# Two unread products taken out ahead of the height and width sums of each image

## The chip, the cores and the metric

The kernel runs on one core of a Trainium2 chip. The metric is the device time of one execution in microseconds (us). TensorE multiplies matrices and writes its results into the eight banks of the accumulation memory (`ps`, 512 fp32 columns each); VectorE (DVE in the profile), ScalarE (ACT) and GpSimd (POOL) do the elementwise work; SyncE (SP) starts most transfers. The profile shows TensorE as two rows: PE for the products and PEld for the loads of their weights, which may run beside the products ahead of them.

## The reference, cut to what matters

The reference is a chain of four layers on 8 images of 16 x 16 positions and 192 channels: two attention layers with relative position terms (L0 in windows of 14 x 14, with an MLP; L1 over the whole image), a causal attention with a mixture of experts, and a plain attention with a second mixture. The change touches the position terms of L0 and L1 alone:

```
Rh = rel_pos_h[coords]; Rw = rel_pos_w[coords]
rel_h = einsum('bhwc,hkc->bhwk', r_q, Rh)
rel_w = einsum('bhwc,wkc->bhwk', r_q, Rw)
attn  = attn + rel_h[..., :, None] + rel_w[..., None, :]
```

For each row (or column) of the image the queries of its 16 positions are multiplied with a table that belongs to that row. The kernel calls the results height and width sums, and keeps them in `relt`, from where they enter the scores as one more product.

## The kernel before, in words

**Stages.** The kernel has a first part (the layers L0, L1 and L2, until about 950 us), the routed expert tiles (until about 1100 us) and a last part (L3 and L4). The first part works on two images at a time (im 0 and 1) in four turns. In it the attention of one image runs together with the steps before the attention of the other one: projections, normalisation, queries, keys and values.

**What sets the order.** On each engine the order of the work is written out by hand, as a string of letters in the classes `TensorOrder`, `VectorOrder` and `ScalarOrder`. `play` walks along such a string. `S` is one token of scores (for a unit of two heads: front scores, whose maximum VectorE takes, and back scores, to which ScalarE applies the exponential), `T` turns the maxima over, `V` is a value product, `W` one unread product (`fill`), and `c` or `n` is the next step of the other image. These strings are the same in both kernels; `fill`'s other calls stay as well.

**The place of the change.** `qkv_a` (from line 778) is TensorE's side of queries, keys, position sums and values for one image of L0 or L1. Its steps, each one letter `c` or `n` of the strings:

- queries 0 and 1 into bank 6 and query 2 and key 0 into bank 7;
- keys 1 and 2 into bank 6 (`k12_mm`), which ScalarE copies out (`kz`, line 1242, `k12_ready`);
- the first half of the position sums, into bank 7, once VectorE has taken query 2 and key 0 out of it (`q2k0_ready`);
- the second half, into bank 6, once ScalarE has taken the keys out of it (`k12_ready`);
- the value rows (`value_rows`), into bank 7, once VectorE has copied the first half out of it (`half_kept`).

Each half is 32 products of 128 rows by 32 columns with 48 moving columns (line 817). In the trace each fp32 product is two instructions, so a half shows as 64, and a `fill` (128 x 128 weights, 256 moving columns) as two. VectorE copies each half twice into `relt` (line 1811, position_sums at 1647 ff.): by row and, where the head's part is a width sum, turned. After the second half it gives `strips_ready`, for which the first scores of that image wait.

**Five kinds of place.** There are 16 such stages (4 turns, 2 images, L0 and L1), and so 32 halves:

- *start*: L0, image 0 of turn 0, before any attention runs (19 to 23 us);
- *between values*: L0, image 0 of turns 1 to 3 (from 247, 481 and 713 us), with a `V` between the halves;
- *between scores*: L0, image 1, in turn 0 (from 43 us) and in turns 1 to 3 (from 285, 519 and 751 us), with scores between the halves;
- *before values*: L1, image 0 (from 117, 351, 583 and 818 us), the halves one behind the other, then a `V`;
- *at the end*: L1, image 1 (from 164, 398, 630 and 865 us), the halves one behind the other, then the value rows at once.

Of the kernel before, what the change touches and what calls it, by code (L numbers as in the profile page):

```python
# [33 lines left out]
NTOK = HH * WW  # L34
# [305 lines left out]
def program(nc, a, out, per):  # L340

    with ExitStack() as ctx:
# [135 lines left out]
        ps = ctx.enter_context(nc.psum_tensor("ps", [128, 8, 512], F32))  # L478
# [105 lines left out]
        def _(pe):  # L584
            plans = TensorOrder
            def mm(o, w, m, start=True, stop=True):
                return pe.matmul(o, w, m, start=start, stop=stop)  # L587

            def fill(o):

                mm(o.rearrange("p (f k) -> p f k", f=2), ident[:, :], ident[:, :].unsqueeze(1).to_broadcast([128, 2, 128]))
# [174 lines left out]
            def quad_b(l, xi, s, bank, at):  # L766
                for c in range(2):
                    last = mm(ps[:, bank, at:at + NTOK], wts[l.name][:, c, s * 128:(s + 1) * 128], xi[:, c, :],
                              c == 0, c == 1)
                return last  # L770

            def value_rows(l, xi, bank):
                for i in range(2):
                    for c in range(2):
                        last = mm(ps[:, bank, i * D:(i + 1) * D], xi[:, c, i * 128:(i + 1) * 128],
                                  wts[l.name][:, c, l.values_at:l.values_at + D], c == 0, c == 1)
                return last

            def qkv_a(q, l, im):

                xi = xt[:, :, im * NTOK:(im + 1) * NTOK]
                xk = xp if l.pad else xi
                if l.dense:
                    quad_b(l, xi, 0, 6, 0)
                    quad_b(l, xi, 1, 6, NTOK).then_inc(*q.adds("q_mm"))
                    yield
                    quad_b(l, xi, 2, 7, 0)
                    quad_b(l, xi, 3, 7, NTOK).then_inc(*q.adds("k_mm"))
                    yield
                    pe.wait_ge(*q.next("q_ready"))  # L790
                    value_rows(l, xi, 6).then_inc(*q.adds("v_mm"))
                    yield
                    pe.wait_ge(*q.next("k_ready"))
                    return
                quad_b(l, xi, 0, 6, 0)
                quad_b(l, xi, 1, 6, NTOK).then_inc(*q.adds("q01_mm"))
                yield
                quad_b(l, xi, 2, 7, 0)
                quad_b(l, xk, 3, 7, NTOK).then_inc(*q.adds("q2k0_mm"))
                yield  # L800
                pe.wait_ge(*q.next("q01_ready"))
                quad_b(l, xk, 4, 6, 0)
                quad_b(l, xk, 5, 6, NTOK).then_inc(*q.adds("k12_mm"))
                yield
                rwt = relw[l.name]
                if l.pad:
                    pe.wait_ge(ld_rel, 16 * len(loads_rel))
                qi = (qn if l.pad else qt[:, im]).rearrange("p s (h w) -> p s h w", h=HH)
                for half in range(2):
                    pe.wait_ge(*q.next("k12_ready" if half else "q2k0_ready"))  # L810
                    fill(ps[:, 7 - half, 0:NTOK])
                    o = ps[:, 7 - half, 0:QUADS * 128].rearrange("p (s h w) -> p s h w", s=QUADS, h=8)
                    for k in range(8):
                        at = 8 * half + k
                        for j in range(QH):
                            r = slice(32 * j, 32 * j + 32)
                            last = pe.matmul(o[r, :, k, :], rwt[:, at % l.rel, r], qi[:, :, at, :],  # L817
                                             start=k == 0, stop=True, skip_group_check=True)
                    last.then_inc(*q.adds("rel_mm"))
                    yield  # L820
                pe.wait_ge(*q.next("half_kept"))
                value_rows(l, xk, 7).then_inc(*q.adds("v_mm"))
                yield

            def first_a(q, im):

                yield
                yield
                if q.starting and not im:
                    for _ in range(3):  # L830
                        fill(ps[:, 4, NTOK:T])
                if q.starting and im:
                    pe.wait_ge(*q.next("v_ready"))
                pe.wait_ge(*q.next("n_rows"))
                rows_in = 2 * (1 - im)
                for c in range(2):
                    for i in range(2):
                        last = pe.transpose(ps[0:CH + 1, 6 + c, i * 128:(i + 1) * 128],
                                            xn[:, rows_in + i, c * CH:c * CH + CH + 1], ident[:, :])
                last.then_inc(*q.adds("n_turned"))  # L840
                yield
                if q.starting and not im:
                    for _ in range(4):
                        fill(ps[:, 4, NTOK:T])
                pe.wait_ge(*q.next("n_xt0"))
                pe.wait_ge(*q.next("n_xt1"))
                if q.starting and not im:
                    pe.wait_ge(ld_qkv, 16 * (len(loads_qkv) + len(loads_keys)))
                yield from qkv_a(q, L0, im)
# [47 lines left out]
            def chain_a1(q, im):  # L897
# [44 lines left out]
                pe.wait_ge(*q.next("xt0_ready"))  # L942
                pe.wait_ge(*q.next("xt1_ready"))
                yield from qkv_a(q, L1, im)

            def chain_a2(q, im):

                yield from back(q, im, "after qkv")
                yield from project(q, L1, im)
                yield from normed(q)  # L950
                flip(q, xn, im)
                yield
                pe.wait_ge(*q.next("xt_ready"))
                yield from qkv_a(q, L2, im)
# [1521 lines left out]
```

## Time and profile before

| | |
|---|---|
| time of three runs | 1616.38, 1617.57, 1619.2 us; median 1617.57 us |
| the profiled execution | 1618.84 us, of which its span (first to last instruction) 1616.9 us |
| mean granted TensorE clock over the span | 0.993 of full speed |
| PE busy | 1465.9 us (91%) in 15946 instructions |
| PEld busy | 1134.0 us (70%) |
| DVE busy | 766.8 us (47%) |
| ACT busy | 538.0 us (33%) |
| POOL busy | 152.3 us (9%) |
| chain that ended last, by engine | PE 78%, DVE 14%, ACT 5%, issue 2%, DMA 1% |

The chain that ended last is followed back from the last instruction: at each step to what released it, or else to the instruction ahead of it on its engine. Its shares say whose work the span consists of. A row of the timeline gives start, length, engine, line, output and inputs with partitions x columns, the count, and in brackets how long the engine had been idle and what ended that; "issue" means that nothing in the profile was waited for.

### The profile page before, as it was taken

The page shows a single profiled execution, that of the slowest core. Times are in us where ns is not written, and L with a number is a line of the kernel's source. Part 1 is how long each engine was busy: PE and PEld are TensorE (multiplying, and loading weights), DVE is VectorE, ACT ScalarE, POOL GpSimd, SP SyncE. Part 2 cuts the span into 40 slices and gives each one's busy share as a digit, 9 for nine tenths or more (in the row PEclk, how much of TensorE's full clock was granted, in tenths as well). Part 3 has the DMA queues.
Part 4 walks back from the last instruction along what each step waited for, and adds up shares of the span by engine and source line. Part 5 has one row for each costly group of instructions (what it writes and reads, how often), then busy time and mean ns, then how long its engine had stood idle before and what let it go on. Part 6 is the DMA issues. An engine that isn't in the chain of part 4 may idle for free.

```text
span 1616.9 us, 36613 instructions
## 1 busy us (share of the span) xinstructions
PE 1465.9 (91%) x15946; PEld 1134.0 (70%) x15946; DVE 766.8 (47%) x1918; ACT 538.0 (33%) x829; POOL 152.3 (9%) x189
## 2 busy tenths in 40 slices
PE   7898999899899899988998989999999899899887
PEld 5677667677676677666776679986666667667566
DVE  5433455433545343364534434134654654654553
ACT  1243332333332333323332331123343343343342
POOL 1000001000000000000022101022120120110000
PEclk9999999999999999999999999999999999999999
DMA  9500000000000000000000436741000000000000
GB/s 314 231 2 1 2 1 2 2 2 2 1 2 2 1 2 1 1 2 2 2 21 23 133 90 201 204 139 54 1 20 11 2 21 1 11 1 1 11 1 11
DMA packets 28723, 61.92 MB, mean 38 GB/s; under 512 B 4490, under 2 KB 20845, under 8 KB 26932
## 3 DMA queue, kind: packets, MB, share of 16 engines
q1 hardware_dynamic: 19762, 48.70, 9.5%
q0 software_dynamic: 3072, 6.30, 1.3%
q10 hardware_dynamic: 5730, 4.58, 0.9%
q8 instruction: 127, 2.08, 0.5%
q14 instruction: 32, 0.25, 0.1%
HBM read 37.74 MB, written 21.82 MB: 37 GB/s over the span
## 4 chain that ended last, share of the span: by engine, by line
PE 78%; DVE 14%; ACT 5%; issue 2%; DMA 1%; POOL 0%; SPq 0%; DVEq 0%
PE ps L587 66%; DVE neg L1728 5%; ACT ring L1211 3%; PE ps L704 2%; PE ps L618 2%; PE ps L762 2%; PE ps L817 2%; PE ps L659 1%; PE ps L1033 1%; PE ps L647 1%; DVE negp L1720 1%; DVE neg L1726 1%; DVE qm L1741 1%; PE ps L1056 1%; DVE moms L1791 1%
## 5 line engine op out<-in xcount | busy, mean ns | idle before, releaser
L1211 ACT ACTIVATE ring<-ps 128x1024 f32<-128x1024 f32 (+1 forms) x240 | 231.0, 980 | 374.2 <-PE ps L587 310.9
L1728 DVE TENSOR_REDUCE neg<-ps 128x4 f32<-128x1024 f32 x192 | 234.7, 1224 | 226.0 <-PE ps L587 225.9
L587 PE MATMUL ps<-kz,qt 32*128 32x256 f32 x1152 | 159.0, 399 | 44.3 <-DVE neg L1728 22.0
L587 PE MATMUL ps<-qm,kz 32*128 32x256 f32 x1152 | 150.7, 403 | 6.8 <-ACT pkp L1211 4.4
L587 PEld LDWEIGHTS ps<-kz,qt 32*128 32x128 f32 x1152 | 89.8, 184 | 80.3 <-DVE neg L1728 40.5
L1496 POOL TENSOR_TENSOR rstds<-ves,nhalf 128x2 f32<-128x2 f32 x56 | 39.3, 702 | 974.0 <-DVE ves L1798 974.0
L587 PE MATMUL ps<-rw,relt 32*128 32x256 f32 (+1 forms) x864 | 117.4, 372 | 0.7 <-ACT xt L1254 0.7
L587 PE MATMUL ps<-ident 128*128 128x256 f32 x332 | 105.4, 412 | 8.5 <-DMA halves<-in_halves 7.9
L587 PE MATMUL ps<-ring,v 128*32 128x256 f32 (+1 forms) x1536 | 100.6, 374 | 11.5 <-ACT ring L1211 11.5
L587 PE MATMUL ps<-xt,lw 97*128 97x256 f32 x416 | 97.6, 385 | 3.3 <-ACT xt L1327 2.1
L587 PEld LDWEIGHTS ps<-qm,kz 32*128 32x128 f32 x1152 | 83.8, 185 | 22.8 <-issue 8.9
L587 PE MATMUL ps<-relt,rw 32*128 32x256 f32 x768 | 97.1, 379 | 0.0
L1254 ACT ACTIVATE xt<-ps 97x512 f32<-97x512 f32 x72 | 42.9, 596 | 143.7 <-PE ps L762 143.5
L587 PEld LDWEIGHTS ps<-xt,lw 97*128 97x128 f32 x416 | 76.0, 190 | 20.6 <-ACT xt L1327 5.0
L587 PEld LDWEIGHTS ps<-rw,relt 32*128 32x128 f32 (+1 forms) x864 | 80.7, 187 | 7.4 <-issue 3.2
L587 PE MATMUL ps<-ring,rw 96*128 96x128 f32 x624 | 76.2, 275 | 0.4 <-DVE ring L2267 0.4
L587 PEld LDWEIGHTS ps<-ident 128*128 128x128 f32 x332 | 55.7, 197 | 25.8 <-issue 12.3
L587 PEld LDWEIGHTS ps<-ring,rw 96*128 96x128 f32 x624 | 72.8, 192 | 0.7 <-issue 0.6
L587 PEld LDWEIGHTS ps<-ring,v 128*32 128x32 f32 x1536 | 39.4, 110 | 46.0 <-ACT ring L1211 16.9
L587 PEld LDWEIGHTS ps<-relt,rw 32*128 32x128 f32 x768 | 63.3, 188 | 2.5
L587 PE MATMUL ps<-lw 32*128 32x256 f32 x384 | 54.4, 399 | 10.4 <-DVE neg L1728 4.1
L1720 DVE TENSOR_REDUCE negp<-ps 128x2 f32<-128x392 f32 x48 | 26.6, 562 | 76.6 <-PE ps L587 76.6
(286 smaller groups left out, 2615.4 us busy)
## 6 DMA issues: line engine op xcount, KB each, us to landing
rw<-in_moe SPq DMA_DIRECT2D x39, 384.0 KB, 3.6
rows_by_expert<-late SPq DMA_DIRECT2D x8, 1536.0 KB, 21.2
rw<-rows_by_expert SPq DMA_DIRECT2D x39, 96.0 KB, 3.0
rows_by_expert<-zone ACTq DMA_DIRECT2D x39, 96.0 KB, 3.7
lw<-in_moe SPq DMA_DIRECT2D x1, 1920.0 KB
out<-xall SPq DMA_DIRECT2D x4, 384.0 KB, 2.6
fc<-in_fc SPq DMA_DIRECT2D x2, 576.0 KB
xall<-in_x SPq DMA_DIRECT2D x1, 1152.0 KB, 18.4
```

The source lines that it names most:

```text
L587: return pe.matmul(o, w, m, start=start, stop=stop)
L618: last = pe.matmul(ps[:, b + j, half * 128:half * 256 + 128], qb[r, im, l.rows_of[s], hs], kb[r, im, s, 0:128 + 128 * half], start=False, ...
L647: last = pe.matmul(ps[:, b + j, half * NTOK:NTOK + half * 128], kb[r, im, s, hs], qm[r, s, half * 128:NTOK], start=False, stop=True, skip_ ...
L659: pe.matmul(o, w[:, :], m[:, :].unsqueeze(1).to_broadcast([128, 2, 128]), start=True, stop=False, skip_group_check=True)
L704: last = pe.transpose(ps[:, 5, half * 128:half * 128 + 128], neg[:, l.noted[s], half, :], ident[:, :])
L762: last = pe.transpose(ps[0:CH + 1, 6 + c, i * 128:(i + 1) * 128], z[:, 2 * im + i, c * CH:c * CH + CH + 1], ident[:, :])
L817: last = pe.matmul(o[r, :, k, :], rwt[:, at % l.rel, r], qi[:, :, at, :], start=k == 0, stop=True, skip_group_check=True)
L1211: act.activation(dst, src, ACT.Exp).then_inc(*q.adds("exp_done"))
L1254: act.activation(xt[:, :, im * NTOK:(im + 1) * NTOK], ps[0:CH + 1, 6:8, 0:NTOK], ACT.Copy)\
L1496: pool.tensor_tensor(rstds2[:, part, i2], ves[:, part, i2], nhalf[:, 0:2], ALU.pow)\
L1720: dve.tensor_reduce(negp[:, s % 2, j0:j0 + 2], ps[:, b:b + 2, 0:NPAD], AX.X, ALU.max, negate=True)\
L1728: ins = dve.tensor_reduce(at, ps[:, b:b + 2, :].rearrange("p j (f k) -> p j f k", f=2), AX.X, ALU.max, negate=True)
```

## The change

One line goes: the call of `fill` at the head of each half of the position sums. It wrote 256 columns of products of the unit matrix with itself into the bank that the half writes next, and nothing read them. The wait in front of it stays and is now the wait of the half's first product.

```diff
--- before.py
+++ after.py
@@ -808,7 +808,6 @@
                 qi = (qn if l.pad else qt[:, im]).rearrange("p s (h w) -> p s h w", h=HH)
                 for half in range(2):
                     pe.wait_ge(*q.next("k12_ready" if half else "q2k0_ready"))
-                    fill(ps[:, 7 - half, 0:NTOK])
                     o = ps[:, 7 - half, 0:QUADS * 128].rearrange("p (s h w) -> p s h w", s=QUADS, h=8)
                     for k in range(8):
                         at = 8 * half + k
```

TensorE's program loses 32 products; on VectorE, ScalarE, GpSimd and SyncE nothing changes but line numbers. On TensorE, in the stage *at the end* of turn 0 (L1, image 1), the rows of before are these (`xt,lw` are the projections, `ident` the unread product, `qt,rw` a half, `lw,xt` the value rows, `kz,qt` the first scores):

```order
L587 MATMUL ps<-gst,ggrp 96x2 x2
L587 MATMUL ps<-ring,v 32x256 x16
L587 MATMUL ps<-xt,lw 128x256 x12
L587 MATMUL ps<-ident 128x256
L817 MATMUL ps<-qt,rw 32x3x16 x32
L587 MATMUL ps<-ident 128x256
L817 MATMUL ps<-qt,rw 32x3x16 x32
L587 MATMUL ps<-lw,xt 128x192 x4
L587 MATMUL ps<-kz,qt 128x256 x4
```

and those of the changed kernel:

```order
L587 MATMUL ps<-gst,ggrp 96x2 x2
L587 MATMUL ps<-ring,v 32x256 x16
L587 MATMUL ps<-xt,lw 128x256 x12
L816 MATMUL ps<-qt,rw 32x3x16 x64
L587 MATMUL ps<-lw,xt 128x192 x4
L587 MATMUL ps<-kz,qt 128x256 x4
```

The two halves now stand one behind the other without anything between them. In the stage *between scores* of turn 1, also on TensorE, the difference is this (`relt,rw` and `qm,kz` are back scores, `ring,v` a value product, `ident,neg` the turned maxima, `qm,zone` back scores of padded positions):

```order
 L587 MATMUL ps<-relt,rw 128x256 x2
-L587 MATMUL ps<-ident 128x256
-L817 MATMUL ps<-qn,rw 32x3x16 x32
+L816 MATMUL ps<-qn,rw 32x3x16 x32
 L587 MATMUL ps<-qm,kz 128x256 x2
 L587 MATMUL ps<-relt,rw 128x256 x2
```

```order
 L587 MATMUL ps<-ring,v 32x256 x4
 L704 MATMUL ps<-ident,neg 128x128 x2
-L587 MATMUL ps<-ident 128x256
-L817 MATMUL ps<-qn,rw 32x3x16 x32
+L816 MATMUL ps<-qn,rw 32x3x16 x32
 L587 MATMUL ps<-qm,zone 98x60 x4
```

Here each half keeps its neighbours and only the unread product ahead of it is gone.

## Rows read from the trace of the kernel before

**Rows 1.** The page: busy time, and the chain that ended last.

```profile
PE 1465.9 (91%) x15946; PEld 1134.0 (70%) x15946; DVE 766.8 (47%) x1918; ACT 538.0 (33%) x829; POOL 152.3 (9%) x189
PE 78%; DVE 14%; ACT 5%; issue 2%; DMA 1%; POOL 0%; SPq 0%; DVEq 0%
```

**Rows 2.** Chain around *before values* of turn 0: start us, us, what.

```profile
117.20 0.82 PE ps L817 x64
118.02 0.63 PE ps L587 x2
118.64 0.82 PE ps L817 x64
```

**Rows 3.** Chain around the second half *between scores*, turn 1.

```profile
289.01 0.37 PE ps L704 x2
289.38 0.43 PE ps L587 x2
289.81 0.82 PE ps L817 x64
```

**Rows 4.** Timeline *before values*, turn 0: start us, us, engine, line, operation.

```profile
114.77 1.99 PE L587 MATMUL ps<-xt,lw 97*128 97x256 f32 x8
116.80 0.69 ACT L1242 ACTIVATE kz<-ps,one 128x512 f32<-128x512 f32 x1
117.12 0.75 PEld L817 LDWEIGHTS ps<-qt,rw 128*32 128x32 f32 x64 [0.33 <-issue]
118.08 1.20 DVE L1811 COPY_PREDICATED relt<-turned_row,ps 128x384 f32<-128x384 int32 x2 [6.03 <-PE ps L817]
118.57 0.75 PEld L817 LDWEIGHTS ps<-qt,rw 128*32 128x32 f32 x64 [0.33 <-issue]
```

**Rows 5.** Timeline *at the end*, turn 0.

```profile
163.82 0.75 PEld L817 LDWEIGHTS ps<-qt,rw 128*32 128x32 f32 x64 [0.33 <-issue]
164.78 1.20 DVE L1811 COPY_PREDICATED relt<-turned_row,ps 128x384 f32<-128x384 int32 x2 [1.84 <-PE ps L817]
166.09 1.27 PEld L587 LDWEIGHTS ps<-lw,xt 97*128 97x128 f32 x8
167.59 0.31 PEld L587 LDWEIGHTS ps<-kz,qt 32*128 32x128 f32 x8 [0.23 <-DVE relt L1811]
```

**Rows 6.** Timeline *between values*, turn 1.

```profile
248.34 1.35 DVE L1811 COPY_PREDICATED relt<-turned_row,ps 128x336 f32<-128x336 int32 x4 [1.92 <-PE ps L817]
250.22 1.27 PEld L587 LDWEIGHTS ps<-lw,xp 97*128 97x128 f32 x8
251.89 0.29 PEld L587 LDWEIGHTS ps<-zone,qt 32*128 32x128 f32 x5 [0.40 <-issue]
```

**Rows 7.** Timeline *between scores*, turn 0 and turn 1.

```profile
44.20 0.20 PEld L704 LDWEIGHTS ps<-ident,neg 128*128 128x128 f32 x2 [0.21 <-DVE neg L1734]
46.62 1.03 ACT L1211 ACTIVATE ring<-ps 128x1024 f32<-128x1024 f32 x1 [2.25 <-PE ps L587]
47.95 0.19 PEld L587 LDWEIGHTS ps<-zone,qt 32*128 32x128 f32 x2
...
284.52 1.03 ACT L1211 ACTIVATE ring<-ps 128x1024 f32<-128x1024 f32 x1 [3.49 <-PE ps L587]
285.80 0.30 PEld L587 LDWEIGHTS ps<-qm,kz 32*128 32x128 f32 x4
...
287.84 1.02 ACT L1211 ACTIVATE ring<-ps 128x1024 f32<-128x1024 f32 x1 [1.73 <-PE ps L587]
290.56 0.26 PEld L587 LDWEIGHTS ps<-qm,zone 32*98 32x98 f32 x8
```

**Rows 8.** Timeline at the *start*.

```profile
19.93 2.93 DVE L1811 COPY_PREDICATED relt<-turned_row,ps 128x336 f32<-128x336 int32 x10 [0.75 <-PE ps L817]
21.36 1.27 PEld L587 LDWEIGHTS ps<-lw,xp 97*128 97x128 f32 x8 [0.25 <-DVE relt L1811]
```

**Rows 9.** Windows, turns 1 and 2: busy us of each engine (instructions), clock last but two.

```profile
284.90:290.90 6.00, 6.00 (x197) 4.39 (x196) 2.90 (x8) 2.24 (x3) 0.00 (x0) 1.00 0.01 3
290.90:294.30 3.40, 2.21 (x40) 1.88 (x38) 1.22 (x6) 1.01 (x3) 0.00 (x0) 1.00 0.03 5
294.30:297.70 3.40, 3.40 (x32) 2.84 (x32) 0.00 (x0) 0.00 (x0) 0.00 (x0) 0.50 0.00 0
524.70:528.10 3.40, 2.21 (x41) 1.88 (x37) 1.25 (x6) 1.01 (x3) 0.00 (x0) 1.00 0.02 5
```

**Rows 10.** Timeline, first half *between scores*, in turns 1, 2 and 3.

```profile
284.98 0.75 PEld L817 LDWEIGHTS ps<-qn,rw 128*32 128x32 f32 x64 [0.33 <-issue]
...
518.82 0.75 PEld L817 LDWEIGHTS ps<-qn,rw 128*32 128x32 f32 x64 [0.33 <-issue]
...
750.98 0.75 PEld L817 LDWEIGHTS ps<-qn,rw 128*32 128x32 f32 x64 [0.33 <-issue]
```

## The prediction

> **What bounds the kernel now.** I read the page first. PE is busy for 91% of the span, no other engine for more than 47%, and the chain that ended last runs through PE for 78% of the span and through DVE for 14% [rows 1]. So a microsecond that TensorE need not spend is a candidate for a gain, but only where the chain goes through that very piece; where it goes through VectorE or ScalarE at that moment, TensorE only arrives earlier at a wait. The second view is therefore the chain of waits, cut to the stretch around each of the 32 halves. In 30 of them the pieces follow one another as PE, half, PE; the exceptions are the first half of turn 0 *between scores* and the second half at the *start*, where it goes through VectorE. The third view is the timeline of the same stretches, for what stands close behind the chain: which other engine would hold TensorE if it came earlier.
>
> **What one unread product costs.** Between two halves it takes 0.63 us of the chain [rows 2]: the half ahead ends its piece at 118.02 and the next begins at 118.64. Much of that is not streaming. Each half's first weight load follows 0.33 us of idle time [rows 4], in which the full-width product in front of it runs out before products of 32 columns may begin. Without the unread product the two halves have the same form and no such gap between them. The 0.63 us also holds behind scores (32 rows wide) and behind value products, since one gap is left of two. Where full-width products stand ahead (projections, turned maxima) the gap to the half stays and only the product itself goes, 0.43 us [rows 3]. By the places: 15 unread products stand behind full-width work (12 first ones and 3 second ones *between scores*) and 17 behind other work. On TensorE alone that is 15 x 0.43 + 17 x 0.63 = 17.2 us. This is the upper end. Now the covers, place by place.
>
> *Before values* (4 stages). The projections' products end at 114.77 + 1.99 = 116.76, and the first half starts at 117.12 - 0.43 = 116.69 [rows 4]. Its loads take 0.75 us, so the second could start at 117.44. It needs bank 6, from which ScalarE copies the keys at 116.80 for 0.69 us, until 117.49 [rows 4]; with a handover of 0.05 to 0.14 us it starts near 117.58, against 118.57 now. That is 0.99 us. Behind it come a value product and only then the value rows; VectorE's copies of the first half would end at 118.08 - 0.43 + 1.20 = 118.85, before these. So 4 x 0.99 = 3.96 us.
>
> *At the end* (4 stages). The value rows follow the halves at once and need bank 7, so VectorE's copies of the first half are late next. They start 0.96 us behind the half's start, and take 1.20 us: 164.78 - 0.43 + 1.20 = 165.55, plus 0.05 us handover (at the *start* the value rows begin at 21.36, right behind such copies, [rows 8]): 165.60 against 166.09 [rows 5]. The gain is 0.5 us and not 1.06. The first scores also wait for the second half's copies (0.23 us idle there now [rows 5]); these follow directly on the first half's and so are 0.67 us earlier, which doesn't bind. So 4 x 0.5 = 2.0 us.
>
> *Between values* (3 stages). TensorE alone gives 0.43 + 0.63 = 1.06 us. The copies of the first half would end at 248.34 - 0.43 + 1.35 = 249.26, the value rows then begin at 249.31 against 250.22 [rows 6], a gain of 0.91; the scores behind them now stand behind a gap of 0.40 us that is partly a wait for the second half's copies, and these come 1.06 us earlier. I take 0.95 us: 3 x 0.95 = 2.85 us.
>
> *Between scores*, turn 0. Behind the first half the turned maxima already wait 0.21 us for VectorE (DVE neg) [rows 7], which doesn't depend on the unread product: gain 0. Behind the second, the next scores start at 47.95; their bank is being read by ScalarE's exponential until 46.62 + 1.03 = 47.65 [rows 7]. Only 0.2 us can be had of 0.63.
>
> *Between scores*, turns 1 to 3. Behind the first half the same exponential ends at 284.52 + 1.03 = 285.55 and the scores start at 285.80 [rows 7]: with the handover 0.15 us. Behind the second half nothing stands near: the exponential ends at 287.84 + 1.02 = 288.86, 1.7 us before the scores begin at 290.56 [rows 7], so the whole 0.43 us. So 0.2 + 3 x 0.58 = 1.94 us.
>
> *Start*. The first gives 0.43 us. The second gives nothing: VectorE copies from 19.93 for 2.93 us without a pause, started by the first half, and the value rows wait for it [rows 8].
>
> **Sum.** 3.96 + 2.0 + 2.85 + 1.94 + 0.43 = 11.2 us. Nothing is added or moved; the waits that are now exposed (keys, first half's copies, exponential) are already in the sum. SyncE's and GpSimd's queues get their triggers earlier with the rest. Further on, other engines' work in the first part starts from TensorE's results behind these places, so I carry the gain through undiminished; the routed tiles and the last part contain no such stage and only begin earlier. The profiled execution would go from 1618.84 to 1607.6 us. Its time is 1.27 us above the median of the runs shown, so I count from the median: 1617.57 - 11.2 = 1606.4 us.
>
> **A cost with no row: the clock.** The clock stood at full speed through most of the first part, with one fall to 0.50 of it (1.2 GHz) at 294.3, behind the stage *between scores* of turn 1 [rows 9]. That fall has a price: from turn 1 to turn 2 the same half comes 518.82 - 284.98 = 233.84 us later, from turn 2 to turn 3 only 750.98 - 518.82 = 232.16 us [rows 10], so 1.68 us. Ahead of it PE was busy 2.21 us of 3.40; in turn 2 the same stretch was just as busy (2.21 us) and the clock held [rows 9]. One such fall more or less is thus chance, and as large as the spread of the three runs. From below, the change could bring no further fall; from above, one in each of the 16 stages, 26.9 us. I take none: in this very turn PE was busy 6.00 of 6.00 us around the two halves [rows 9], and the idle part ahead of the fall lies behind them, where the change takes nothing out.
>
> The Trainium skill says in "TensorE: Matmul & The Clock Gate" (section "What's actually happening") that the throttled state is the default and that activity releases it. By that rule the unread products would be there to hold the clock, and taking out the widest products next to the narrowest ones speaks against this change. The trace shows a fall in one of four equal turns with all of them in place, so they don't decide it alone.
>
> **Rivals.**
> - *All of it comes back.* If ScalarE's and VectorE's work shifts along with TensorE more than I think (the banks free earlier since their own releasers are earlier), the gain is the 17.2 us of TensorE alone: 1600.4 us. For it: 30 of 32 halves are on the chain. Against it: the exponential and the copies have fixed lengths and start from products ahead of the removed piece. 8%.
> - *New waits cost more than their overlap.* A product that waits for another engine starts with an empty queue. If each newly exposed wait (keys and first copies in 11 stages, 22 in all) adds 0.25 us, the gain is 11.2 - 5.5 = 5.7 us: 1611.9 us. For it: the idle 0.33 us ahead of each narrow group [rows 4]. Against it: at the *start* a waiting group starts 0.05 us behind its releaser [rows 8]. 14%.
> - *Hidden anyway.* A second chain, through the exponentials and maxima, runs close behind TensorE's and takes over within a few us of each stage; then less than 3 us is left, about 1616 us. For it: two of 32 halves show this now, and DVE has 14% of the chain. Against it: most of VectorE's and ScalarE's work there waits for PE by 1.8 to 6 us [rows 4 to 6]. 6%.
> - *Slower, by the clock.* If the full-width products do hold the clock, it falls in each stage behind the halves: 16 x 1.68 = 26.9 us against a gain of 11.2, so 1633 us. It decides from seven falls on (7 x 1.68 = 11.8). For it: the fall behind such a stage in turn 1. Against it: the equal stretch of turn 2. 4%.
>
> **How the numbers follow.** The forecast (a gain of 9 to 13 us, 1604.6 to 1608.6, with a fall of the clock more or less 1603 to 1610) has 68%. Its neighbours of 1611.9 and 1600.4 are partly taken in: I give 1601.5 to 1612. A measurement of this kernel can tell about 0.2%, 3.2 us, from no change. Faster by more than that: the forecast and the first two rivals, 90%; within it: 6%; slower: 4%.
>
> **What would show it.** In the profile after: PE's instructions fall by 64, to about 15882; the rows of line 816 *before values* start about 0.9 us apart in place of 1.45, with the second behind ScalarE's kz; *at the end* the value rows' load shows a wait for DVE relt that isn't there now, and start 0.5 us earlier against the projections; *between scores* the scores behind the first half wait for ACT ring, in turn 0 the turned maxima wait about 0.8 us for DVE neg; a turn (232.16 us without a fall) is shorter by 0.95 + 0.58 + 0.99 + 0.5 = 3.0 us. The forecast is wrong if a turn is shorter by less than 2 us, if the clock shows more than two or three falls before 870 us, or if the time lost appears in the routed tiles.

## The result, and the profile after

| | before | after |
|---|---|---|
| median (range) of five runs each | 1618.1 us (1616.38 to 1619.2) | 1607.15 us (1606.05 to 1607.82) |
| the profiled execution, its span | 1618.84, 1616.9 us | 1607.15, 1605.3 us |
| mean granted TensorE clock | 0.993 | 0.992 |
| time at 0.50 of the clock, whole span (first part alone) | 22.1 us (3.4) | 24.4 us (0) |

The ratio is 0.9926 with an interval of [0.991, 0.9942]: the kernel is 11.0 us faster, and 11.69 us in the two profiled executions. The forecast was 1606.4 us. Ratios are of fast runs alone; a run counts as slow when it took over 1.5% more than the fastest of the same kernel, which only four runs of e8 did.

The page of after, busy time and chain, against [rows 1]:

```profile
PE 1450.3 (90%) x15882; PEld 1124.1 (70%) x15882; DVE 766.6 (48%) x1918; ACT 538.0 (34%) x829; POOL 152.3 (9%) x189
PE 77%; DVE 14%; ACT 5%; issue 2%; DMA 1%; POOL 0%; SPq 0%; DVEq 0%
```

TensorE has 64 instructions and 15.6 us of busy time less; the other engines do the same work. Its share of the chain is a point lower. The page can't say where the time went, so the places follow. VectorE and ScalarE run the same instructions in the same order in both kernels. The start of each in before, less its start in after, is the gain up to there; I call it the offset.

*Before values*, timeline of after (start us, length, engine, line, operation, idle time ahead of it), against [rows 4]:

```profile
115.93 1.60 PEld L816 LDWEIGHTS ps<-qt,rw 128*32 128x32 f32 x128 [0.33 <-issue]
116.04 0.69 ACT L1241 ACTIVATE kz<-ps,one 128x512 f32<-128x512 f32 x1
116.89 2.52 DVE L1810 COPY_PREDICATED relt<-turned_row,ps 128x384 f32<-128x384 int32 x4 [5.60 <-PE ps L816]
...
118.68 1.27 PEld L587 LDWEIGHTS ps<-lw,xt 97*128 97x128 f32 x8 [0.41 <-issue]
120.17 0.31 PEld L587 LDWEIGHTS ps<-kz,qt 32*128 32x128 f32 x8 [0.23 <-issue]
```

The two halves are now one row of 128 loads. It lasts 1.60 us, not 2 x 0.75: the second half begins at 115.93 + 1.60 - 0.75 = 116.78, 0.85 us behind the first (1.45 us before) and 0.05 us behind the end of ScalarE's copy of the keys, 116.04 + 0.69 = 116.73. The value rows that follow wait for nobody. The offset grows here from 0.76 to 1.79 us, by 1.03.

*At the end* and *between values* of after, against [rows 5] and [rows 6]:

```profile
161.60 1.60 PEld L816 LDWEIGHTS ps<-qt,rw 128*32 128x32 f32 x128 [0.33 <-issue]
162.56 2.51 DVE L1810 COPY_PREDICATED relt<-turned_row,ps 128x384 f32<-128x384 int32 x4 [1.41 <-PE ps L816]
163.82 1.27 PEld L587 LDWEIGHTS ps<-lw,xt 97*128 97x128 f32 x8 [0.62 <-DVE relt L1810]
165.32 0.31 PEld L587 LDWEIGHTS ps<-kz,qt 32*128 32x128 f32 x8 [0.22 <-DVE relt L1810]
...
245.63 2.93 DVE L1810 COPY_PREDICATED relt<-turned_row,ps 128x336 f32<-128x336 int32 x10 [1.49 <-PE ps L816]
247.04 1.27 PEld L587 LDWEIGHTS ps<-lw,xp 97*128 97x128 f32 x8 [0.36 <-DVE relt L1810]
248.62 0.34 PEld L587 LDWEIGHTS ps<-zone,qt 32*128 32x128 f32 x8 [0.31 <-issue]
```

Both rows of value products now carry a wait that wasn't in before, 0.62 and 0.36 us for VectorE's copies (`relt`). TensorE arrives earlier and stands. The copies themselves run on without a pause. The gains are 0.48 and 0.99 us.

*Between scores* of after, turn 0 and turn 1, against [rows 7]:

```profile
43.62 0.20 PEld L704 LDWEIGHTS ps<-ident,neg 128*128 128x128 f32 x2 [0.83 <-DVE neg L1733]
47.18 0.22 PEld L587 LDWEIGHTS ps<-zone,qt 32*128 32x128 f32 x2 [0.51 <-issue]
...
281.26 1.02 ACT L1210 ACTIVATE ring<-ps 128x1024 f32<-128x1024 f32 x1 [3.49 <-PE ps L587]
282.34 0.30 PEld L587 LDWEIGHTS ps<-qm,kz 32*128 32x128 f32 x4 [0.49 <-ACT ring L1210]
286.67 0.26 PEld L587 LDWEIGHTS ps<-qm,zone 32*98 32x98 f32 x8
```

In turn 0 the wait for `neg` behind the first half is 0.83 us where it was 0.21; nothing is gained by that product. In turn 1 the scores stand 0.49 us for the exponential and begin 0.06 us behind its end. Behind the second half nobody is waited for, and all of the 0.43 us stays.

The clock behind that stage, windows of after (busy us of each engine and instructions, granted clock last but two), against [rows 9]:

```profile
286.90:290.30 3.40, 2.21 (x44) 1.88 (x40) 1.33 (x6) 1.01 (x3) 0.00 (x0) 1.00 0.00 0
290.30:293.70 3.40, 3.20 (x64) 2.21 (x64) 0.00 (x0) 1.40 (x2) 0.00 (x0) 1.00 0.02 5
```

The stretch is just as empty as in before (2.21 of 3.40 us), and the clock stays at 2.4 GHz, where before it went to 1.2 GHz for 3.4 us at 294.3.

| stage | number | forecast us | measured us |
|---|---|---|---|
| start | 1 | 0.43 | 0.45 |
| between scores, turn 0 | 1 | 0.2 | 0.17 |
| before values | 4 | 0.99 | 1.03 |
| at the end | 4 | 0.5 | 0.48 |
| between values | 3 | 0.95 | 0.99 |
| between scores, turns 1 to 3 | 3 | 0.58 | 0.64 |
| sum | 16 | 11.2 | 11.55 |

From 869 us on, behind the last stage, the offset is 13.36 us: 11.55 of the stages, 1.67 of the fall at 294.3 that after doesn't have, and 0.13 that was there ahead of the first half. It stays so through the rest of the first part and into the routed tiles. At 1018 us, with no fall near in either run, it drops to 12.88: there TensorE waits for a transfer of `rw`, in after (first row) 0.47 us longer than in before (second row).

```profile
1004.62 0.39 PE L1128 MATMUL ps<-ident,rw 128*96 128x128 f32 x2 [1.42 <-DMA rw<-rows_by_expert]
...
1017.50 0.39 PE L1129 MATMUL ps<-ident,rw 128*96 128x128 f32 x2 [0.95 <-DMA rw<-rows_by_expert]
```

11.69 are left at the end of the span. Behind the first part after ran 24.4 us at the lower clock and before 22.1 - 3.4 = 18.7 us, which is the direction of the 1.2 us lost there.

### The profile page after: what moved, and what is told of

Same layout as the page of the kernel before. It is cut to its first block, busy times and chain, and to the rows that moved or that the text cites. A ratio compares the mean times of both kernels' runs of the same rounds, so it can differ in the third digit from the quotient of the medians.

```text
span 1605.3 us, 36485 instructions
## 1 busy us (share of the span) xinstructions
PE 1450.3 (90%) x15882; PEld 1124.1 (70%) x15882; DVE 766.6 (48%) x1918; ACT 538.0 (34%) x829; POOL 152.3 (9%) x189
## 4 chain that ended last, share of the span: by engine, by line
PE 77%; DVE 14%; ACT 5%; issue 2%; DMA 1%; POOL 0%; SPq 0%; DVEq 0%
PE ps L587 66%; DVE neg L1727 5%; ACT ring L1210 3%; PE ps L704 2%; PE ps L618 2%; PE ps L762 2%; PE ps L659 1%; PE ps L1032 1%; PE ps L647 1%; PE ps L816 1%; DVE negp L1719 1%; DVE neg L1725 1%; DVE qm L1740 1%; DVE relt L1810 1%; PE ps L1055 1%
## 5 line engine op out<-in xcount | busy, mean ns | idle before, releaser
L587 PE MATMUL ps<-ident 128*128 128x256 f32 x268 | 84.2, 412 | 8.5 <-DMA halves<-in_halves 7.9
L587 PEld LDWEIGHTS ps<-ident 128*128 128x128 f32 x268 | 44.8, 197 | 22.2 <-issue 10.3
## 6 DMA issues: line engine op xcount, KB each, us to landing
xall<-in_x SPq DMA_DIRECT2D x1, 1152.0 KB, 18.4
```

## The experiments

A "fall" is a stretch at 0.50 of the clock; the time at the lower clock is counted within the span. The kernel before had medians of 1619.57, 1618.27, 1618.13 and 1617.63 us beside e1 to e4, e5 to e7, e8 to e11 and e12; each ratio is to these.

**e1, the product kept in the first half only, and e2, in the second only.** Both diffs are to before, at its one line:

```diff
-                    fill(ps[:, 7 - half, 0:NTOK])
+                    if half == 0:          # e2: half == 1
+                        fill(ps[:, 7 - half, 0:NTOK])
```

> The unread product stays ahead of the first half and goes ahead of the second (16 of 32 taken out). Covers as in the prediction: before values 0.63 us each (4 stages, 2.5), at the end only 0.06 each, since VectorE's copies of the first half are then as late as now (166.03 against 166.09), between values 0.5 each (1.5), between scores 0.2 once and 0.43 three times (1.5), start 0: gain 5.8 us, about 1612.3. Rival (all on TensorE's path): 13 x 0.63 + 3 x 0.43 = 9.5 us, 1608.6. Told apart above all in the stages at the end: 0.06 or 0.63 us each.

> The unread product stays ahead of the second half and goes ahead of the first. 0.43 us in each of 12 stages, nothing between scores in turn 0 and 0.15 us in the three others there: gain 5.6 us, about 1612.5. If the two runs of one kind each add up to the whole change (11.0 us measured), the parts are independent. Rival: without the first product the halves find their other waits and less than 3 us comes.

Measured: e1 1615.25 us, ratio 0.9969 [0.9955, 0.9984]; e2 1615.55 us, 0.998 [0.996, 1.0]. Both are 3 us slower than expected, and e2 is barely told apart from before. The sum of both gains is 8.3 us by the medians, against 11.0 together; two falls in the first part of e1's profiled run (6.8 us at the lower clock) and two in e2's (at 239.1 and 471.2) show how much else is in a time. The offsets in stretches without a fall are free of it: a stage of e1 gains 0.77 us *before values* (0.63 expected), 0.06 *at the end* (0.06), 0.55 *between values* (0.5) and 0.44 *between scores* (0.43, turns 1 to 3); of e2 0.40, 0.40, 0.43 and 0.20. Over all stages that is 6.5 and 5.5 us, 12.0 together against the 11.55 of after, so the two parts are nearly independent. *Before values* the products alone are worth 0.77 + 0.43 = 1.20 us; less 0.17 for the keys that is the 1.03 of after. Timeline of e1, *before values* and *at the end*:

```profile
117.30 1.43 PEld L818 LDWEIGHTS ps<-qt,rw 128*32 128x32 f32 x128 [0.33 <-issue]
...
165.43 1.27 PEld L587 LDWEIGHTS ps<-lw,xt 97*128 97x128 f32 x8 [0.77 <-DVE relt L1812]
```

Where the keys are long ready, the loads of both halves take 1.43 us from the first to the last. With the product between they take 118.57 + 0.75 - 117.12 = 2.20 us [rows 4]. That product costs 0.77 us, not the 0.63 that I read from the chain; behind value products (*between values*) it is as much. Behind scores, which are 32 rows wide, the 0.63 holds: the first half *between scores* of turn 1 begins at 281.10 in after and at 284.98 in before, 3.88 us apart, with an offset of 3.26 ahead of it, so 0.62. And *at the end* the removal of the second product alone turns nearly whole into a wait for VectorE, 0.77 us: there the copies are next in line.

**e3, two products in each place** (diff to before: the `fill` line stands twice).

> Two unread products in place of one ahead of each half (64 in all). The second needs no new gap between forms, so 0.43 us each; only 0.21 us between scores in turn 0 and 0.25 us at the start are idle now and take some of it: 32 x 0.43 - 0.46 = 13.3 us slower than before, about 1631.4. Rival (the product's price is mostly the gap of 0.33 us, or other engines give slack): well under 10 us. The clock, if these products hold it, falls less often than in before.

Measured: 1635.5 us, ratio 1.0086 [1.0058, 1.0114]. By the offsets two extra products cost 0.86 us, 0.43 each, in 12 of the 14 stages that have no idle time to cover them, and 0.27 and 0.21 us more in the other two, *before values* of turns 0 and 2. The *start* costs 0.77 and turn 0 *between scores* 0.72: there the idle times of before take 0.09 and 0.14 us. So the products cost 32 x 0.43 - 0.23 = 13.5 us, against 13.3 expected. The rest of the 15.9 us is falls (31.3 us at the lower clock, 22.1 in before) and short stops of TensorE without a releaser (0.67 us at 125.0). So 0.43 us is the price of one such product where nothing covers it, and in this direction there is hardly a cover: a later TensorE makes everybody later.

**e4, four products of 32 columns in place of each one of 128.**

```diff
-                    fill(ps[:, 7 - half, 0:NTOK])
+                    for j in range(QH):
+                        r = slice(32 * j, 32 * j + 32)
+                        mm(ps[r, 7 - half, 0:NTOK].rearrange("p (f k) -> p f k", f=2), ident[:, r],
+                           ident[:, :].unsqueeze(1).to_broadcast([128, 2, 128]))
```

> The unread product of 128 columns is replaced by four of 32 columns each (same 256 moving columns, same form as the half behind it). If much of the price is the gap between forms, the product costs about 0.22 us (four such value products take that in the trace) and no second gap: 0.21 us less behind full-width work, 0.41 us less elsewhere; after the covers a gain of 6.9 us against before, about 1611.2. Rival (no price for the change of form, streaming alone): 0.21 us less everywhere, 4.5 us after the covers, 1613.6.

Measured: 1620.85 us, ratio 1.0004 [0.9989, 1.0019]; nothing of the 8 us came. Timeline of e4, *before values* of turn 0, and two of the rows behind such stages:

```profile
119.26 0.16 PEld L587 LDWEIGHTS ps<-ident 128*32 128x32 f32 x8 [0.33 <-issue]
119.51 0.94 PEld L820 LDWEIGHTS ps<-qt,rw 128*32 128x32 f32 x64
120.36 0.17 PEld L587 LDWEIGHTS ps<-ident 128*32 128x32 f32 x8
...
122.88 0.26 PEld L587 LDWEIGHTS ps<-pkp,vpad 98*32 98x32 f32 x16 [1.24 <-issue]
...
253.62 0.48 PEld L820 LDWEIGHTS ps<-qn,rw 128*32 128x32 f32 x34 [1.01 <-issue]
```

The first three rows bear a part of the theory out: four narrow products take 0.25 us, and half follows half by 120.36 + 0.25 - 119.51 = 1.10 us (1.45 with the wide one, 0.85 without any), which is 0.35 less and not the 0.21 of the rival. So the change of form is a part of the wide one's price. But the second row also has what I had not counted: the 64 loads of a half take 0.94 us behind the narrow products, 0.75 behind the wide one. That takes back all that the first half could gain. In the stages that nothing else disturbs e4 gains 0.34 us *before values*, 0.34 *between values*, 0.05 *at the end* and 0.20 *between scores* (0.17 in turn 0), 3.4 us in all and not 6.9. The other rows show what took that too: TensorE stops for 1.24 and 1.01 us although the profile knows nothing that it waits for. Stops of over 0.5 us of this kind add up to 6.87 us (8 of them) in e4's first part and to 2.0 us (3) in before's. The one ahead of 122.88 is seen in the transfers too: view of them for 119 to 124 us of e4 (packets, MB, share of 16 engines):

```profile
q8 instruction: 2, 0.03, 2.8%
```

A block of the program's instructions came in at 120.3 us, and so at 251.3, 354.3 and 484.3, each 2.4 to 2.9 us ahead of the end of a stop. Such stops aren't tied to the narrow products: e10 below has them with no such product in it, the longest of all among them (start us, us, idle time in brackets; a block came in at 349.4):

```profile
351.81 0.14 PEld L587 LDWEIGHTS ps<-ring,v 128*32 128x32 f32 x3 [1.77 <-issue]
```

That TensorE ran out of instructions is the reading this suggests, and e4's 192 instructions more would make it likelier there. It is not shown: blocks come in all along in before too, mostly without a stop behind them, and no run tested it alone. In the first part, 3.4 us gained in the stages less five stops of its own (4.9 us) and one fall more by 868 us (1.7 us) make -3.2; the offset goes from -0.63 ahead of the first half to -3.30, by -2.7.

**e5, one copy less** (diff to after, in `position_sums`, only for L1's stages).

```diff
-                        own_step(by_row(grid[:, :, lines, :], z, 2))
-                        ins = by_row(grid[:, :, :, lines], turned_z, 0)
+                        ins = by_row(grid[:, :, lines, :], z, 2)
+                        if half:
+                            own_step(ins)
+                            ins = by_row(grid[:, :, :, lines], turned_z, 0)
```

> The changed kernel, and in L1 VectorE copies the first half once and not twice (the turned copy is left out, so relt lacks a part). If the stages at the end are held by these copies, the value rows start 0.5 us earlier in each of the 4 stages at the end: 2.0 us faster than the changed kernel (1607.15), about 1605.1; nothing in the stages before values. Rival: another wait (keys, second half's copies) stands just behind, and under 0.5 us comes in all.

Measured: 1606.15 us, ratio 0.9919 [0.9898, 0.994], 1.0 us faster than after by medians, which is within their spread. The offsets, here of ScalarE's instructions in after less those in e5, decide: 0.55, 0.54, 0.56 and 0.55 us in the four stages *at the end*, and 0 in those *before values*. Timeline of e5, *at the end* of turn 0:

```profile
161.93 1.60 PEld L816 LDWEIGHTS ps<-qt,rw 128*32 128x32 f32 x128 [0.33 <-issue]
162.88 0.62 DVE L1812 COPY_PREDICATED relt<-turned_row,ps 128x384 f32<-128x384 int32 x1 [1.41 <-PE ps L816]
163.59 1.27 PEld L587 LDWEIGHTS ps<-lw,xt 97*128 97x128 f32 x8
```

With the copy gone the value rows follow the halves without a wait: VectorE's two copies were what held the gain *at the end* to 0.5 us.

**e6 and e7, the unread products of the order strings left out as well.** Diff to after: e6 takes all `W` out of the first part's strings, 59 products; e7 also those of the last part. One of six lines:

```diff
-    WITH_A1_L0 = "SScWcSTcSWccScScSTccSccSWcSVcTWcWScccSVScccVccc"
+    WITH_A1_L0 = "SSccSTcSccScScSTccSccScSVcTcScccSVScccVccc"
```

> The changed kernel, and all letters W of TensorE's order strings of the first part go too (59 unread products more). If full-width unread products hold the clock, it now falls many times before 870 us (about once for each of 24 stretches with a W, 1.68 us each, up to 40 us) and the kernel is slower than the changed one. If they only cost, the ones that stand ahead of no wait (5 or 6 a turn, 0.43 to 0.63 us) come back: about 10 us faster, 1597, with falls of the clock as rare as before. I expect between the two: some 5 falls more, 1605.

> As the run before, and the letters W of the last part go as well (59 more). By the clock theory this is the slowest of the three, over 1640 us. By the cost theory some 8 in each of four rounds come back, another 10 to 15 us: about 1585. The last part has the lower share of PE busy and the falls of the clock of the kernel before, so I expect falls there to grow, and a time above that of the run before.

Measured: e6 1645.96 us, ratio 1.0169 [1.0147, 1.0191]; e7 1655.98 us, 1.0215 [1.0191, 1.0238]. I had expected e6 a little faster than after; it is 39 us slower by medians, 38 in the profiled executions. Row of the page of e6, the granted clock in 40 slices (in tenths):

```profile
PEclk8899997899998999998889999999999999999999
```

Two windows of e6, columns as in [rows 9]:

```profile
264.00:277.00 13.00, 9.74 (x112) 7.58 (x112) 8.99 (x23) 1.49 (x4) 0.51 (x1) 1.00 0.01 2
277.00:297.40 20.40, 19.69 (x116) 15.12 (x117) 7.85 (x23) 4.72 (x9) 0.88 (x2) 0.50 0.00 1
```

The stretch of work ahead of that fall in after, as a window:

```profile
247.00:260.10 13.10, 11.09 (x114) 8.51 (x114) 8.98 (x23) 1.53 (x4) 0.39 (x1) 1.00 0.01 2
```

Two rows of after's timeline in it, and the one of e6 that stands at the same place of the work:

```profile
258.76 0.73 PEld L587 LDWEIGHTS ps<-ident 128*128 128x128 f32 x4
260.15 0.19 PEld L587 LDWEIGHTS ps<-kz,qt 32*128 32x128 f32 x2 [0.66 <-DVE negp L1719]
...
276.93 0.29 PEld L587 LDWEIGHTS ps<-kz,qt 32*128 32x128 f32 x2 [1.47 <-DVE negp L1719]
```

In after two `W` stand inside a wait for VectorE's `negp` and 0.66 us of it is left. Without them TensorE stands idle for 1.47 us there, was busy for 9.74 of 13.00 us where it was 11.09 of 13.10 in after, and from 277.0 on gets 1.2 GHz for 20.4 us. In all e6 has 123.8 us at the lower clock, after 24.4. Half of the difference is 49.7 us; 38 were measured. That the 11.7 us between are the products' own time, come back, is an estimate by this difference and not measured apart.

**e8, only the 32 products at the sums** (diff to before: the `W` of the first part out as in e6, the 32 of the change kept).

> The kernel before (an unread product ahead of each of the 32 halves), without the 59 letters W of the first part. Beside the run without these letters and without the 32 products (1645.96 us) it shows whether the 32 hold the clock at all once the others are gone. If they never do: slower than that run by their own price of 11 us, about 1657. If they hold it in part: clearly under that, and fewer us at the lower clock than the 102 of that run's first part.

Measured: 1657.31 and 1673.47 us in the two runs that the ratio counts, 1.0288 [1.0243, 1.0333]; the other four took 1682.79 to 1686.28 us, and the trace is of one of them, so nothing is read from it here. If the 32 held the clock, e8 would stand better than e6. Both are slower than all six runs of e6 (1641.16 to 1651.88 us), and their mean clocks of 0.963 and 0.951 are no higher than e6's 0.957 to 0.965. The quicker one is at what I expected for 32 products that never hold the clock, about 1657. So two runs speak against any hold of the 32 on the clock once the others are gone; they are few, and why the second is 16 us slower stays open.

**e9, the changed kernel once more.**

> The changed kernel once more, on the same chip as the three others of this set, so that they can be compared with it directly: 11 us faster than before, ratio 0.993.

Measured: 1607.36 us, ratio 0.993 [0.9914, 0.9947], as in the first comparison. Its profiled run has 18.4 us at the lower clock and one fall in the first part, at 466.5, where the other run of the same program has none. So the place of a single fall is a property of the run, not of the program. The mean clock of all eleven runs of the changed kernel is 0.991 to 0.996, that of the 69 runs of before beside e1 to e12 0.987 to 0.995: with the 59 `W` in place nothing of the clock was lost with the 32 products.

**e10, the last three `W` of `WITH_A1_L0` left out, and e11, those of `WITH_A1_L1`, `WITH_A2_L2` and `WITH_A3_L2` too** (diff of e10 to after).

```diff
-    WITH_A1_L0 = "SScWcSTcSWccScScSTccSccSWcSVcTWcWScccSVScccVccc"
+    WITH_A1_L0 = "SScWcSTcSWccScScSTccSccScSVcTcScccSVScccVccc"
```

> The changed kernel without the last three letters W of WITH_A1_L0 (98, 103 and 104 us in its turn 0). In the run without any such letter the clock never fell just behind these. Of the three, one stands ahead of scores that wait for nothing and gives 0.4 us, one covers a wait of its own length for VectorE and gives nothing, one gives at most 0.3 us: 0.4 to 0.7 us a turn, 2 to 3 us faster than the changed kernel. By the clock theory a fall more in each turn, 4 x 1.68, and so 4 us slower.

> As the run before, and without the letters W of WITH_A1_L1, WITH_A2_L2 and WITH_A3_L2 too (six a turn, where the run without any letter shows no fall of the clock). Most of them stand ahead of waits of 0.24 to 0.86 us and give nothing; one or two a turn give 0.3 us: 1 to 2 us more than the run before, 3 to 5 us faster than the changed kernel. If the clock holds there only because of them: several falls in 120 to 240 us and its like, and slower.

Measured: e10 1618.54 us, ratio 0.9984 [0.9967, 1.0001]; e11 1619.89 us, 0.9995 [0.9976, 1.0013]: 11 and 12.5 us slower than after, where I had expected 2 to 5 us faster. The medians hide two groups: eight of e10's twelve runs take 1618.15 to 1620.54 us, at mean clocks of 0.986 to 0.988, and four 1610.08 to 1612.86, at 0.991 to 0.993; none is faster than the median of e9. Windows of e10:

```profile
565.20:568.60 3.40, 3.16 (x26) 2.14 (x22) 1.62 (x9) 0.37 (x2) 1.02 (x1) 1.00 0.02 5
568.60:575.40 6.80, 6.37 (x15) 5.15 (x16) 1.34 (x3) 1.80 (x3) 0.00 (x0) 0.50 0.00 0
```

The profiled run of e10 has 46.2 us at the lower clock, that of e9 18.4. Half of the difference is 13.9 us, and the two runs are 1620.19 - 1606.44 = 13.75 us apart. The products' own time does come back, 0.33 to 0.38 us in each of the first three turns by the offsets, but stops without a releaser take more (1.77 and 1.08 us). Where the falls stand is telling: those of e10's first part, at 107.8, 568.6 and 804.1 us, come within 4 us of the place of the last product that was left out, in three of the four turns, and neither e9 nor after has one there. The 3.40 us just ahead of the second were busy for 3.16, so a fall can't be foretold from the window in front of it, as I had tried.

**e12, seven more of them, inside waits that had none** (diff to after).

```diff
-    WITH_A3_L0 = "SccSccWSTcSnWWScScnWcTnSnnSSnSnSVTnSnnSVnV"
+    WITH_A3_L0 = "SccSccWSTcSnWWScScnWcTnSnnSSnSnSVTnSnnWSVnV"
-    WITH_B1_HIDDEN = "SchcSnhTScnhWhSTcWScScTVSWWScVcVnWcnccn"
+    WITH_B1_HIDDEN = "SchcSnhTScnhWhSWTcWScScTVSWWScVcVnWcnccn"
```

> The changed kernel with unread products added inside two waits that still have none: in turns 1 to 3 between scores ahead of the scores that wait 1.2 us for ScalarE (pkp; the place behind which the kernel before fell at 294.3), and in the last part ahead of the turned maxima that wait 1.39 us for VectorE's neg (seven all told, of 0.43 us each). Theory A, an unread product inside a wait costs nothing and makes a fall behind it rarer: no stage gets longer by more than 0.1 us, and the fall at 1167.9, which most runs show, goes; with 20 to 26 us at the lower clock in the changed kernel's runs, at most 3 falls of 1.7 us are to be had: 1602 to 1607 us, ratio to the changed kernel 0.997 to 1.0. Rival B, the clock here does not hang on what is done in these two waits: 1606 to 1609 us with falls at the same places as in the changed kernel. Rival C, the product is not hidden to its end, since the form of the products changes behind it (0.33 us): 7 x 0.33 = 2.3 us slower, about 1609.5 us.

Measured: 1608.4 us, ratio 0.9947 [0.9929, 0.9964]; no better than after (1607.15 and 1607.36). The wait ahead of the scores in the first place is 1.13 us, 1.46 in after, and the scores begin no later, 4.40 us behind the half as there (4.39): the product lies hidden. The windows at the fall at 1167.9 in after, and the same work in e12, 2.5 us later:

```profile
1164.50:1167.90 3.40, 2.18 (x26) 1.70 (x26) 3.30 (x9) 2.18 (x3) 1.44 (x3) 1.00 0.00 0
1167.90:1171.30 3.40, 3.40 (x26) 2.19 (x24) 2.58 (x7) 0.03 (x1) 0.70 (x1) 0.50 0.00 0
...
1167.00:1170.40 3.40, 2.18 (x26) 1.70 (x27) 3.30 (x9) 2.18 (x3) 1.44 (x3) 1.00 0.00 0
1170.40:1173.80 3.40, 3.40 (x35) 2.04 (x34) 3.29 (x9) 0.08 (x1) 0.76 (x1) 1.00 0.00 0
```

The stretch is as empty as before (the added product stands ahead of it), and the fall is gone. The traces of before, e2 and e5 don't have this fall either, so one run without it doesn't show that the product keeps it away. Another fall stands in the first part, at 237.5, and the sum is 24.2 us at the lower clock, as after's 24.4. No kernel tried that leaves out nothing needed is faster than the changed one.

## Why the prediction came out as it did, step by step

- **What bounds.** Borne out. The chain went through TensorE at 30 of 32 halves; the two exceptions are the two whose product gave nothing (0.01 us for the first of turn 0 *between scores* in e2, 0.02 for the second at the *start* in e1). Lying on the chain didn't mean the full price, though: the second product *at the end* gave 0.06 us alone.
- **What one unread product costs.** 0.43 us behind full-width work is exact: e3 shows it in 12 stages, e2 *between values* and, within 0.03, in two kinds more. The 0.63 us was mis-sized between two halves and behind value products, 12 of its 17 places: 0.77 us by e1. I took it from the chain, where a piece ends with its last product; the loads of both halves, 2.20 us with the product and 1.43 without, count the whole gap. Behind scores it held. The upper end of 17.2 us was thus too low, 15 x 0.43 + 5 x 0.62 + 12 x 0.77 = 18.8 us. It did no harm, since covers set the gain wherever it applied.
- **Before values.** 1.03 against 0.99, with the second half 0.05 us behind the keys as forecast. e1 shows the 0.77 of the second product, e3 the 0.43 of a product behind full-width work; the difference between 1.60 and 1.43 us for both halves is the 0.17 that the keys take back.
- **At the end.** 0.48 against 0.5; e5 takes the cover away and the missing 0.55 us comes.
- **Between values.** 0.99 against the chosen 0.95, inside the two ends of 0.91 and 1.06. The wait of 0.36 us is new; the copies are the bound, as said.
- **Between scores.** 0.17 in turn 0, 0.64 in the other turns (0.58 forecast). The handover behind the exponential was 0.06 us where the forecast left 285.80 - 285.55 - 0.15 = 0.10, so the first half brought 0.2 and not 0.15.
- **What would show it.** A turn got shorter by 232.16 - 229.03 = 3.13 us (3.0 forecast), by the first half between scores in after:

```profile
281.10 0.75 PEld L816 LDWEIGHTS ps<-qn,rw 128*32 128x32 f32 x64 [0.33 <-issue]
...
510.13 0.75 PEld L816 LDWEIGHTS ps<-qn,rw 128*32 128x32 f32 x64 [0.33 <-issue]
...
739.15 0.75 PEld L816 LDWEIGHTS ps<-qn,rw 128*32 128x32 f32 x64 [0.33 <-issue]
```

- **Carried through undiminished.** Held to 0.5 us: the offset stays at 13.36 until 1018 us and loses 0.48 there, in the routed tiles, since one transfer didn't come earlier by as much as TensorE did. That 11.55 of the stages and 11.7 at the end are so near each other is partly luck: 1.67 us for the fall that went, these 0.48 and the 1.2 lost with the falls that came later nearly cancel.
- **The clock.** For these 32 products "none" was right: the mean clock of the changed kernel's runs is that of before, and e8 against e6 (two runs) gives no sign that they hold it. The reason that I gave was too wide. I argued from one fall in four equal turns that a fall is chance and that unread products decide little. One fall's place is chance (e9); the number of falls is not: without the 59 `W` some 50 us are lost by the clock. The same argument failed in my expectations of e6, e10 and e11; for e7 I had expected more time at the lower clock than in e6, and it came (175.0 us). What sets the 32 apart is where they stand: ahead of work that was ready, with PE busy 6.00 of 6.00 us around them [rows 9], while most of the `W` fill time in which TensorE has nothing else (of the 1.29 us of e10's three a turn only 0.33 to 0.38 came back). That is argued from these rows and from e6, e8 and e10; no run moved one and the same product from the one kind of place to the other.
- **The cited rule.** The Trainium skill says in "TensorE: Matmul & The Clock Gate" (section "What's actually happening") that activity releases the throttle. In its direction e6 and e7 agree, at a mean clock of 0.962 and 0.947 against 0.992. Against this change it decided nothing: its runs show mean clocks of 0.991 to 0.996, those of before 0.987 to 0.995.
- **The rivals.** *All of it comes back* fell with e5: a copy's length is fixed and binds, and the stages gave 11.55 us. *New waits cost more* fell with 0.05 and 0.06 us of handover. *Hidden anyway* held for the places it named, turn 0 and the start, and no others. *Slower, by the clock* needed seven falls; after has none in the first part and e9 one.

## What to carry to other kernels

Price an unread product by what stands behind it. Ahead of ready work on the engine that bounds, it costs its streaming (0.43 us here) and the change of form around it (up to 0.77 us together). Inside a wait for another engine it costs nothing and can be worth two to three times its length in clock (59 of 0.43 us held some 50 us, e10's 12 some 14), but need not be: e12's seven more brought nothing. When it goes, the gain at each place ends at the next engine's release, which is read from the same stretch of the timeline: here copies, keys and exponential held the gain to 11.55 of 18.8 us.

## What the runs showed of the hardware

- A fall lasted mostly 3.4 or 6.8 us, but up to 20.4 us at a stretch in e6, and each 3.4 us cost 1.67 us of time. They came behind stretches in which PE had been busy for 2.2 (before, after) as well as for 3.2 of 3.4 us (e10).
- Four unread products of 32 columns in place of a wide one save the idle 0.33 us between forms, but the 64 loads of the half behind them take 0.94 us in place of 0.75 (e4).
- TensorE can stop for 0.8 to 1.8 us with nothing to wait for, and in e4 and e10 most such stops ended 2.4 to 2.9 us behind the transfer of a block of instructions; the cause is not shown.
- A waiting product started 0.05 to 0.06 us behind its releaser, also when the wait had been only 0.1 to 0.6 us long (keys, exponential and copies in after).
